# Float32 products for the first images of a two-block convolution, and border cells filled by GpSimd

## The edit

For image 0 in conv 1 and images 0 and 1 in conv 0 (`WHOLE`) the operand stays float32: VectorE normalises it in one pass (`op0`, `op1`), and TensorE does one float32 product per tap in place of three float16 ones, with unscaled weights. For image 0 the reciprocal deviation is made by VectorE but for its power, which POOL takes. The split of the weights moves to where image 1 in conv 1 and image 2 in conv 0 need it. `pad1`, the border cells, are filled by POOL in four steps from image 1 on; `SHIFTS_FIRST` loses its one shifted job, small tiles are held per image in place of two in turn, and the order of all work is ranked anew by latest starts counted back from due times (`latest_starts`).

```diff
-SHIFTS_FIRST = (0, 0, 1)
+SHIFTS_FIRST = (0, 0, 0)
...
-FIRST, PERIOD, AHEAD, SECOND = 35.99, 19.24, 20.19, -70.0
+WHOLE = (2, 1)
+EARLY = 1
+FIRST, MARGIN = 44.18, 653.7
+STRETCH = (1.91, 2.73, 0.7)
+SOONER = (-6.56, -9.22)
+PATIENCE, RANK = 0.13, 0
...
-def steps_of(delta):
-    return [(hl, tap) for hl in PRODUCTS for tap in range(TAPS[delta])]
+def whole(conv, n):
+    return n < WHOLE[conv]
+def steps_of(job, delta):
+    return [(hl, tap) for hl in (("whole",) if whole(job.conv, job.image) else PRODUCTS) for tap in range(TAPS[delta])]
 def columns(job):
     return OUT * L1_ROWS if job.conv else REG * L0_ROWS[job.part][1]
+def step_time(job):
+    return (4 if whole(job.conv, job.image) else 1) * COLUMN * columns(job) + ROUND
...
+            if whole(0, n):
+                item(n, ("op0", n, p), "dve", one_pass("dve", rows * REG) + TIME["edges"]["dve"], ("means", 0, n), ("rstd", 0, n))
+                continue
+            before = [] if whole(0, n - 1) else [("lo0", n - 1, len(parts_of(n - 1)) - 1)]
...
+            if n < EARLY:
+                item(n, ("var", kind, n), "dve", TIME["var"], ("copy", kind, n))
+                item(n, ("pow", kind, n), "pool", TIME["pow"], ("var", kind, n))
+                item(n, ("rstd", kind, n), "dve", TIME["mend"], ("pow", kind, n))
+            else:
+                item(n, ("rstd", kind, n), "pool", TIME["chain"], ("copy", kind, n), *after(("rstd", kind), n))
...
+            if whole(1, n):
+                item(n, ("op1", n, p), "dve", one_pass("dve", rows * SIDE), ("pad1", n), ("rstd", 1, n))
+                continue
...
+        op0 = [sb(f"op0_{n}", [P, REG + 1, REG + 1]) for n in range(WHOLE[0])]
+        w_whole = sb("w_whole", [P, 512])
...
+            def weight_rest(c):
+
+                dve.wait_ge(w_hi_ready, 1)
+                nc.vector.scalar_tensor_tensor(w_lo[0][:], w_base[0][:], scale[:, 0:1], w_hi[0][:], ALU.mult,
+                                               ALU.subtract).then_inc(weights_ready, 1)
...
-                job, bank, turns = finished[n, 0, k]
+                _, bank, turns = finished[n, 0, k]
                 r0, rows = L0_ROWS[k]
                 dve.wait_ge(turned[bank], 2 * turns)
-                lanes = H if job.shift else P
-                for first in range(0, P, lanes):
-                    at = first ^ (H * job.shift)
-                    area = xs[n % XB][first:first + lanes, r0:r0 + rows, 0:REG]
-                    psum = acc[at:at + lanes, bank, 0:rows * REG].rearrange("p (y x) -> p y x", x=REG)
-                    nc.vector.scalar_tensor_tensor(area, psum, unscale0[first:first + lanes, 0:1], area, ALU.mult,
-                                                   ALU.add).then_inc(added, 1)
+                area = xs[n % XB][:, r0:r0 + rows, 0:REG]
+                psum = acc[:, bank, 0:rows * REG].rearrange("p (y x) -> p y x", x=REG)
+                nc.vector.scalar_tensor_tensor(area, psum, FFT_SCALE if whole(0, n) else unscale0[:, 0:1], area, ALU.mult,
+                                               ALU.add).then_inc(added, 1)
 
             def region_stats(n, k):
 
...
+            def variance_of(kind, n):
+                variance(nc.vector, dve.wait_ge, step, kind, n).then_inc(var_ready[kind], 1)
+            def mended(kind, n):
+                dve.wait_ge(root_ready[kind], n + 1)
+                mend(nc.vector, step, kind, n)
+                dve.wait_ge(rstd_ready[kind], n + 1)
+            def normalise0(n, p):
+                r0, rows = parts_of(n)[p]
+                to, bottom = op0[n], r0 + rows == REG
+                dve.wait_ge(centred[0], n + 1)
+                dve.wait_ge(rstd_ready[0], n + 1)
+                dve.wait_ge(constants, 1)
+                done(nc.vector.tensor_scalar(to[:, r0:r0 + rows, 0:REG], xs[n][:, SRC + r0:SRC + r0 + rows, SRC:SIDE],
+                                             neg_mean[0][n][:, 0:1], rstd[0][n][:, 0:1], ALU.add, ALU.mult))
+                settle()
+                if bottom:
+                    done(nc.vector.memset(to[64:128, REG - 1, 0:REG], 0.0))
+                done(nc.vector.memset(to[32:64, r0:r0 + rows, REG - 1], 0.0))
+                nc.vector.memset(to[96:128, r0:r0 + rows - bottom, REG - 1], 0.0).then_inc(op0_ready, 1)
+            def normalise1(n, p):
+                r0, rows = pieces_of(n)[p]
+                area = xs[n][:, r0:r0 + rows, :]
+                dve.wait_ge(pad1_ready, n + 1)
+                dve.wait_ge(rstd_ready[1], n + 1)
+                nc.vector.tensor_scalar(area, area, neg_mean[1][n][:, 0:1], rstd[1][n][:, 0:1], ALU.add,
+                                        ALU.mult).then_inc(op1_ready, 1)
+            def fold(n):
+                dve.wait_ge(rstd_ready[1], n + 1)
+                step(nc.vector.tensor_tensor(dev[n][:], var[1][n][:], rstd[1][n][:], ALU.mult))
+                dve.wait_ge(base_ready, 1)
+                dve.wait_ge(small_in, 6 * 16)
+                nc.vector.scalar_tensor_tensor(centres(w_whole), unit[:], dev[n][:, 0:1], centres(w_base[1]), ALU.mult,
+                                               ALU.add).then_inc(folded, 1)
...
+                to = stage[:, k // 2, 512 * (k % 2):512 * (k % 2) + 512]
+                act.wait_ge(centred[1], n + 1)
+                if whole(1, n):
+                    nc.scalar.activation(to, acc[:, bank, :], ACT.Identity, bias=out_bias[n][:, 0:1]).then_inc(evicted, 1)
+                else:
+                    act.wait_ge(guarded, n + 1 - WHOLE[1])
+                    nc.scalar.activation(to, acc[:, bank, :], ACT.Identity, bias=out_bias[n][:, 0:1],
+                                         scale=unscale1[n][:, 0:1]).then_inc(evicted, 1)
...
+            def weight_copy():
+
+                act.wait_ge(w_in[1], 3 * 16)
+                nc.scalar.activation(w_whole[:], w_base[1][:], ACT.Identity).then_inc(base_ready, 1)
...
+            def fill_edges(n):
+                X = xs[n % XB]
+                pool.wait_ge(centred[1], n + 1)
+                if n == EARLY:
+                    pool.wait_ge(pad1_ready, EARLY)
+                for edges, fill, area in ((row_edges, row_fill, X[:, 0:SIDE:SIDE - 1, :]),
+                                          (column_edges, column_fill, X[:, 1:SIDE - 1, 0:SIDE:SIDE - 1])):
+                    done(nc.gpsimd.tensor_scalar(fill[:], edges[:], neg_mean[1][n][:, 0:1], None, ALU.mult))
+                    filled = nc.gpsimd.tensor_tensor(area, area, fill[:], ALU.add)
+                    if edges is row_edges:
+                        done(filled)
+                filled.then_inc(pad1_ready, 1)
+                pool.wait_ge(pad1_ready, n + 1)
 
...
+            def power_of(kind, n):
+                pool.wait_ge(var_ready[kind], n + 1)
+                nc.gpsimd.tensor_tensor(root[kind][n][:], var[kind][n][:], half[:], ALU.pow).then_inc(root_ready[kind], 1)
...
+                if job.conv and whole(1, n):
+                    pe.wait_ge(op1_ready, place["op1"][n, piece_of(job)])
+                    pe.wait_ge(folded, n + 1)
+                elif job.conv:
                     pe.wait_ge(hi1_ready, place["hi1"][n, piece_of(job)])
                     pe.wait_ge(folded, n + 1)
+                elif whole(0, n):
+                    pe.wait_ge(op0_ready, place["op0"][n, part_of(job)])
+                    pe.wait_ge(w_in[0], 16)
+                    pe.wait_ge(constants, 1)
                 else:
-                    pe.wait_ge(lo0_ready, place["lo0"][n, part_of(job)])
+                    pe.wait_ge(hi0_ready, place["hi0"][n, part_of(job)])
                     pe.wait_ge(weights_ready, 1)
-                    if n < 2:
-                        pe.wait_ge(constants, 1)
...
-                        w = (w1_lo if hl == "hl" else w1_hi)[n % 2]
-                        rhs = (lo1 if hl == "lh" else hi1)[n % 2]
+                        w = {"whole": w_whole, "hh": w1_hi[n % 2], "hl": w1_lo[n % 2], "lh": w1_hi[n % 2]}[hl]
+                        rhs = {"whole": xs[n % XB], "hh": hi1[n % 2], "hl": hi1[n % 2], "lh": lo1[n % 2]}[hl]
                         y, rows, cols = L1_ROWS * job.part + dy, L1_ROWS, OUT
                     else:
-                        w = w_lo[0] if hl == "hl" else w_hi[0]
-                        rhs = hl0[n % 2][:, int(hl == "lh")]
+                        w = {"whole": w_base[0], "hh": w_hi[0], "hl": w_lo[0], "lh": w_hi[0]}[hl]
+                        rhs = op0[n] if hl == "whole" else hl0[n % 2][:, int(hl == "lh")]
                         y, rows, cols = L0_ROWS[job.part][0] + dy, L0_ROWS[job.part][1], REG
                     mm = nc.tensor.matmul(acc[H * j:H * j + H, turn.bank, 0:rows * cols].rearrange("p (y x) -> p y x", x=cols),
                                           w[lanes, col:col + H], rhs[lanes, y:y + rows, dx:dx + cols],
```

(202 more changed lines are left out.)

321 lines of the change are left out of this document (129 added, 192 removed).

## What the kernel has to compute

```python
def _gn(v, G=16, eps=1e-5):
    ...
    m = jnp.mean(g, axis=(2, 3, 4), keepdims=True)
    s = jnp.var(g, axis=(2, 3, 4), keepdims=True)
    return ((g - m) / jnp.sqrt(s + eps)).reshape(v.shape)
...
x = x + _L0_conv_ref(_gn(x), L0_conv_weight, L0_conv_bias, 1, 1)
x = x + _L1_conv_ref(_gn(x), L1_conv_weight, L1_conv_bias)
```

## Baseline

| what | value |
|---|---|
| median of 3 runs | 214.77 us (214.57 to 215.21) |
| the profiled execution's own time | 214.85 us |
| its span in the trace | 213.1 us |
| TensorE (PE) busy | 204.3 us, 96% |
| VectorE (DVE) busy | 143.9 us, 68% |
| ScalarE (ACT) busy | 143.8 us, 67% |
| GpSimd (POOL) busy | 110.1 us, 52% |
| products with zeros (line 815) | 102, 27.0 us |

### Profiler output for the unedited kernel

One profiled execution on the slowest core, in us unless ns is written; L12 is line 12 of the kernel. 1 busy time (PEld: TensorE's weight loads), 2 busy tenths in 40 slices (PEclk: granted clock), 3 DMA queues, 4 the chain that ended last, 5 costly groups with the idle time before them and its releaser, 6 DMA issues.

```text
span 213.1 us, 7992 instructions
## 1 busy us (share of the span) xinstructions
PE 204.3 (96%) x3322; PEld 122.7 (58%) x3325; DVE 143.9 (68%) x292; ACT 143.8 (67%) x182; POOL 110.1 (52%) x348
## 2 busy tenths in 40 slices
PE   7999898999999999999999999999999999999990
PEld 2344546556567557755675576556765777555550
DVE  3668789899579967995799669965673476242200
ACT  2106330697499879874888889598958896699522
POOL 5513470405677767666768673878646803630000
PEclk9999999999999999999999999999999999999998
DMA  6899991000995079528940625052605172336336
GB/s 232 287 329 416 408 411 74 0 3 3 256 383 168 3 197 353 159 98 251 349 113 3 200 84 118 5 179 80 146 0 166 37 195 104 102 103 195 107 105 192
DMA packets 12373, 35.23 MB, mean 165 GB/s; under 512 B 2288, under 2 KB 2544, under 8 KB 12336
## 3 DMA queue, kind: packets, MB, share of 16 engines
q1 hardware_dynamic: 12336, 34.71, 49.5%
HBM read 17.93 MB, written 16.78 MB: 163 GB/s over the span
## 4 chain that ended last, share of the span: by engine, by line
PE 87%; SPq 4%; DMA 3%; DVE 2%; issue 2%; ACTq 0%; DVEq 0%; ACT 0%
PE acc L871 79%; PE acc L815 4%; DMA x<-x 3%; PE psg L802 2%; DVE bn L553 2%; SPq L496 1%; SPq L479 1%; PE psg L804 1%; SPq L505 1%; ACTq L312 0%; SPq L506 0%; DVE hl L609 0%; SPq L497 0%; SPq L504 0%; SPq L508 0%
## 5 line engine op out<-in xcount | busy, mean ns | idle before, releaser
L871 PE MATMUL acc<-lo,w_hi 64*64 64x512 f16 x768 | 84.3, 380 | 0.0
L871 PE MATMUL acc<-hi,w_hi 64*64 64x512 f16 x768 | 83.9, 380 | 0.0
L871 PE MATMUL acc<-hi,w_lo 64*64 64x512 f16 x768 | 83.8, 380 | 0.0
L710 ACT ACTIVATE stage<-acc,out_bias,unscale 128x512 f32<-128x512 f32 x64 | 47.9, 773 | 19.0 <-PE acc L871 18.6
L626 DVE SCALAR_TENSOR_TENSOR lo<-x,rstd,hi 128x1040 f16<-128x1040 f32 (+3 forms) x36 | 41.9, 1177 | 14.7 <-ACT hi L701 14.6
L871 PE MATMUL acc<-hl,w_hi 64*64 64x374 f16 (+1 forms) x576 | 44.9, 328 | 1.9 <-DVE hl L609 1.0
L553 DVE BATCH_NORM_STATS2 bn<-x 128x6 f32<-128x374 f32 (+6 forms) x88 | 43.9, 547 | 3.7 <-DMA x<-x 3.6
L871 PEld LDWEIGHTS acc<-lo,w_hi 64*64 64x64 f16 x768 | 35.6, 107 | 17.2
L871 PEld LDWEIGHTS acc<-hi,w_lo 64*64 64x64 f16 x768 | 35.7, 107 | 16.5
L871 PEld LDWEIGHTS acc<-hi,w_hi 64*64 64x64 f16 x768 | 35.6, 107 | 16.6 <-issue 0.4
L701 ACT ACTIVATE hi<-x,rstd 128x1040 f16<-128x1040 f32 (+3 forms) x36 | 38.5, 1078 | 2.7 <-POOL rstd L427 1.3
(11 more groups left out here) (108 smaller groups left out, 171.4 us busy)
## 6 DMA issues: line engine op xcount, KB each, us to landing
out<-stage SPq DMA_DIRECT2D x39, 256.0 KB, 3.4
x<-x SPq DMA_DIRECT2D x8, 715.0 KB, 6.6
x<-x SPq DMA_DIRECT2D x8, 552.5 KB, 8.4
x<-x SPq DMA_DIRECT2D x8, 455.0 KB, 7.5
out<-stage SPq DMA_DIRECT2D x7, 512.0 KB, 2.7
x<-x SPq DMA_DIRECT2D x8, 390.0 KB, 4.0
out<-stage SPq DMA_DIRECT2D x22, 128.0 KB, 2.6
w_base<-w SPq DMA_DIRECT2D x1, 256.0 KB, 2.7
```

What stands on the lines that cost most here:

```text
L710: nc.scalar.activation(stage[:, k // 2, 512 * (k % 2):512 * (k % 2) + 512], acc[:, bank, :], ACT.Identity, bias=out_bias[n % 2][:, 0:1], s ...
L871: mm = nc.tensor.matmul(acc[H * j:H * j + H, turn.bank, 0:rows * cols].rearrange("p (y x) -> p y x", x=cols), w[lanes, col:col + H], rhs[l ...
```

## On the chip

New time over old: 1.0278, so slower.

The changed kernel took 221.12 us (median of 4 runs, 220.86 to 221.62), the kernel before beside it 214.67 us (213.90 to 215.21). The ratio is 1.0278, with a 95% interval of 1.0227 to 1.0329: slower by about 6 us (6.4 by the medians). The profiled execution took 220.86 us, its span is 218.9 us against 213.1 us, and the granted clock is 1.00 (0.997 before).

The account below looks back on a forecast made before the run. TensorE was taken to bound the kernel. Conv 1 opening earlier (-9.5 us) and float32 work behind that opening (+5.6 us) summed to -3.9 us, giving 210.9 us, 80% range 207.6 to 216.0.

Parts of the forecast that it names:

- POOL's border fill: On POOL, the longer fill of border cells was to hide behind a busy TensorE, at no cost in the sum.
- the earlier opening of conv 1: Conv 1 of image 0 was to open at about 35.5 us in place of 44.98, 9.5 us earlier.
- The start: Conv 0 of image 0 was to start at about 20 us, two earlier, after its sums were read at 16.68 us.
- The price of conv 0: TensorE's conv 0 work was put at some 4.7 us per image, with a third more for float32.
- The gap behind conv 0: Before conv 1 of image 0 opens, a gap of some 3 us was to be left for image 1.
- The float32 work: TensorE was to need a third more: 5.6 us behind conv 1's opening; conv 0's 3.1 us lay in the earlier opening.
- the strongest way to a slower end: Float32 products on TensorE at half the assumed rate: 26.1 us of float16 work become 70, not 35; end near 245 us.

## Afterwards

### Why the prediction was wrong

The prediction was 210.9 us, faster by about 4; the kernel became 6 us slower, outside the range. Two steps failed: POOL's border fill was put at nothing, and the earlier opening of conv 1 was put at 9.5 us. The fill is the main cause of the loss that was measured. The opening is the larger error of the sum, and it alone would have taken the time out of the range: without the fill on POOL the kernel still took 216.72 us.

**The border fill, put at nothing.** The prediction said that POOL's longer border fill hides behind a busy TensorE. It doesn't: with the fill back on VectorE, the order made anew for it and nothing else undone, the changed kernel took 216.72 us in place of 221.12, which is 4.4 us of the 6.4 us lost. With most of the fill left out and the order kept it took 218.47 us. Moved alone into the kernel before, the fill made it 13.7 us slower. POOL was busy only half the span, which looks like room. But between two images POOL's work is one chain: moments, mean, fill, deviation, fold, then the moments of the next image. In the changed kernel four fill steps average 0.64, 0.58, 0.84 and 0.48 us, 2.5 us without the gaps, where VectorE needed two of 0.36; the simulation that fixes the order allowed 1.6 us for them. For image 2 the way from the mean to the folded weights grew from 7.5 us (fill on VectorE) to 10.2 us. TensorE runs its queue in order, so the group sums that wait for POOL's moments hold up the products behind them: behind the opening 2.7 us of such waits, and 0.7 us for folded weights, in the changed kernel, and none with the fill on VectorE. From 58 to 200 us TensorE was busy for 138.49 of 142 us with the fill on POOL and for all 142 with it on VectorE.

**The opening, wrong by 6 us.** Conv 1 was to open 9.5 us earlier, at 35.5 us; it opened at 41.46 us, 3.5 earlier. The start was right, but by luck: conv 0 was to begin at about 20 us, some 3 us after image 0's sums were read at 16.68, and it began at 19.66; but the sums were read 3.7 us earlier, at 13.02, and the way from there took 6.6 us.

The price of conv 0 was wrong. The prediction took 4.7 us an image, an average over the whole stretch from 22.11 us on, in most of which conv 0 and conv 1 fill TensorE together, and a third more: 12.5 us for two images. It took 17.3 us, from 19.66 to about 37.0. In windows of 1 us of the changed kernel 16 to 20 float32 records are in flight from 27 to 31 us and 8 to 10 from 31 to 37 (a record that reaches into two windows counts in both). Two of the windows, with the busy time and instructions of PE and PEld, then granted clock, DMA share and GB/s:

```profile
29.00:30.00 1.00, 1.00 (x20) 0.63 (x16) 1.00 1.05 426
32.00:33.00 1.00, 1.00 (x10) 0.47 (x8) 1.00 0.89 351
```

The kernel's code gives the likely reason: an unshifted job puts four of its six taps on one pair of quadrants and two on the other (`TAPS`), and no job of conv 1 is there yet to fill the gap. So one pair has 24 taps for the two images. At two records of some 385 columns one after the other, 0.83 ns for each column, a tap takes 0.64 us, and 24 of them 15.4 us, an estimate from the records; spread evenly over four quadrants they would be 11.6 us. The change also took away the one shifted job, but by the same estimate that is two taps of image 0, 1.3 us at most. No run changed this, so the reason is worked out and not tried.

The gap behind conv 0 was wrong too: 4.5 us in place of some 3. VectorE, in order, stood 1.4 us before the last addition of image 1's conv 0 with image 0's border and deviation queued behind it, and then made 1.5 us of image 1's statistics before image 0's operand.

**The float32 work, sized nearly right.** The prediction assumed a third more TensorE time, 5.6 us in conv 1 and 3.1 in conv 0; at four quadrants the records give 5.1 and 2.9, 8.0 us in all. So the strongest way to a slower end that the prediction named, float32 at half the assumed rate, didn't happen. That the float32 work lies on the path is shown too: with three quarters of the rows in most float32 products, 6.8 us less, the kernel ended 4.3 us earlier. In the new order it was no net cost: without float32 the changed kernel took 226.39 us with the fill on POOL, 5.3 us more, and 218.83 us with the fill on VectorE, 2.1 us more.

**What is left.** With the fill on VectorE the kernel is still 1.7 us slower than the one before (ratio 1.0078, 1.0049 to 1.0106). Along TensorE's path that adds up: the opening gave 3.5 us, and the float32 work of conv 1 behind it took 5.1. Counted the other way, in float16 the new order by itself is 3.5 us slower than the old one (218.83 against 215.38 us, ratio 1.0138, 1.0058 to 1.0218), and the float32 products take part of it back. Which of the new ranks or moved steps costs the 3.5 us was not taken apart. No run here shows float32 as a gain over the kernel before.

### What to carry to other kernels

An engine that is busy half the time may have no room: what counts is the length of its chain from one image's sums to the next, when another engine's in-order queue waits at the end of that chain. A step that leaves a fast engine for a slow one has to be priced by its whole latency there, gaps and all, and tried alone. A price averaged over a whole kernel need not hold at its start, where half of TensorE's quadrants may stand empty. And an order of work that was chosen for one variant is no fair ground for another: float16 lost in the order made for float32, and float16 in its own order is still the fastest kernel here.

### What the runs showed of the hardware

POOL's additions and products of one element per partition mostly take 0.19 us in the changed kernel, but some of them 1.1 to 1.3 us. The timeline of VectorE in the changed kernel from 92.6 us on:

```profile
92.69 2.52 DVE L707 SCALAR_TENSOR_TENSOR lo<-x,rstd,hi 128x1105 f16<-128x1105 f32 x2
```

The timeline of POOL over the same stretch:

```profile
92.91 1.13 POOL L467 TENSOR_TENSOR square<-mvs,shift 128x1 f32<-128x1 f32 x1 [0.25 <-POOL w_lo L923]
94.11 1.13 POOL L468 TENSOR_TENSOR square<-square,mvs 128x1 f32<-128x1 f32 x1
95.33 0.19 POOL L469 TENSOR_TENSOR mvs<-mvs,shift_sq 128x1 f32<-128x1 f32 x1
```

VectorE makes two low halves there, each 1.3 us long from two inputs in SBUF. POOL's step at 94.11 us ends at 95.24, as the second of them ends at 95.21, and the next one is back at 0.19 us; the step of 1.13 us at 92.91 ends at 94.04, just after the first. The Trainium skill, "SBUF — State Buffer", section "SBUF: two separate sides", says that VectorE and GpSimd share one pair of ports as an exclusive lock, which a VectorE operation with two SBUF inputs takes against a GpSimd operation that reads SBUF, and that the loser waits for the whole instruction. This trace agrees: the short step lasts as long as the long one. So a step that is added to POOL's chain may cost a whole VectorE operation. The fill has four steps, and its third took 1.72 us in place of 0.60 at 164.85 us, while VectorE made a low half:

```profile
164.85 1.72 POOL L859 TENSOR_SCALAR column_fill<-column_edges,neg_mean 128x126 f32<-128x126 f32 x1
```

```profile
164.81 1.30 DVE L707 SCALAR_TENSOR_TENSOR lo<-x,rstd,hi 128x1040 f16<-128x1040 f32 x1
```

A float32 product in a 64 x 64 tile costs four passes. The slope shows it, with three quarters of the rows in most float32 products: a record of 384 columns took 488 ns, one of 512 columns 594 ns, 0.83 ns for each column, which is two cycles of the 2.4 GHz clock, and each call has two records. The Trainium skill, "FP8 and Floating Point Precision", section "TensorE Precision Notes", also speaks of four passes for true float32; the slope agrees.
